# Reciprocal square root in 8 VectorE steps in place of 11, in an attention and feed-forward kernel on eight cores

## The chip, the cores and the metric

The kernel runs on one Trainium2 chip, on 8 cores at once, with no exchange between them. The time of a run is that of its slowest core, in microseconds (us) of device time. TensorE (PE) does matrix products, VectorE (DVE), ScalarE (ACT) and GpSimd (POOL) work on elements, SyncE (SP) issues most transfers. Each engine runs its own list of instructions in order and waits on semaphores that others raise.

## The reference, cut to what matters

The input x has 4096 rows of 256. It is normalised by row, and then two branches read it; their results are added to x.

```python
xn = layernorm(x)                       # (x - mean) / sqrt(var + 1e-5)
x = x + global_attention(xn)            # 16 heads of 16, all 4096 keys, gated weights
      + two_local_layers(xn)            # 8 heads of 64, windows of 128

def layer(x):                           # of the local branch, twice
    q, k, v = split(shift_token(x) @ wqkv)
    q = q / max(norm(q), 1e-12) * qs    # by head, k alike
    q, k = rotary_xpos(q, k)
    x = x + local_attention(q, k, v) @ wo
    h = shift_token(x)
    h = (h - mean) / sqrt(var + 1e-5) * lg + lb
    a, g = split(h @ w1 + b1)
    return x + (a * gelu(g)) @ w2 + b2
```

Three places need a reciprocal square root: the first layernorm, the norms of q and k, and the layernorm inside a layer.

## The kernel before, in words

A core owns 512 rows of the result. It reads all 4096 rows, in 8 chunks of 512, because the global attention needs every key.

**Chunks** (`normalised`, L1303 and on, `split`, `chunk_transposed`). For each chunk VectorE takes the statistics of the rows, computes the reciprocal root of the variance on 128x4 values, and normalises four tiles (L1322). TensorE transposes them (L687) and makes keys (L966) and values (L973). VectorE splits the keys into bf16 parts (L1329, L1332, L1334), which go to memory and come back later in the layout of the scores. ScalarE issues the load of chunk c + 2 once TensorE has transposed chunk c.

**Phases.** After the chunks there are five phases of 32 slots. Phase 0 only finds the largest score of each query of the first head group: TensorE computes scores in bf16 (L710) into PSUM and VectorE reduces them (L1349, 1.2 us each), 64 reductions a head group. Phases 1 to 4 each take the real scores of one group (L732), their exponentials on ScalarE (L1082) and the products with the values (L744), while the maxima of the next group go on until phase 3. At the end of a phase the maxima are split into three bf16 parts (`max_split`, L1361 to L1367), and SyncE moves these into a row of the queries (L483); TensorE can't start the next phase's scores before that. In the phases 2 to 4 the accumulated heads are also copied, transposed and divided (`heads_out`, L1385, L1387); in the last phase TensorE waits for this before the third score of slot 2.

**Local layers.** The two local layers work on 7 tiles of up to two windows. A tile is a list of steps, and a fixed table places the steps into the chunks and slots, so each engine interleaves them with the global work in an order written out beforehand. Within a slot there are four quarters; VectorE reduces a pending maximum between them. In a tile VectorE sums squares (`squares`, L1408), takes the reciprocal root of the 32 sums of a row (`norms`, L1418 and `rsqrt`), and multiplies q by it (`q_over_norms`, L1430); GpSimd computes the rotation before that (L621, L627) and multiplies k by the root (L636). After the local attention, `normed_stats` takes statistics, the reciprocal root of 128x2 variances, and `normed` writes the normalised rows (L1474, L1475), which TensorE transposes (L880).

**The reciprocal root** (`rsqrt`, L1277 to L1301). VectorE has 20 of them: 8 for the chunks (128x4 values), 7 for the norms (128x32) and 5 inside the layers (128x2). Each starts from a guess made of the number's bits: a shift by one (L1295), then a constant minus it (L1296); three rounds of Newton's iteration of three multiplies follow (L1298 to L1300). Every step needs the one before, and waits for it by the semaphore `v_rsq`. After a step, `between(step)` may put one pending maximum into the chain: `in_chain` does so after the steps 3, 6 and 9, where one is pending.

Of the kernel before, what the change touches and what calls it, by code (L numbers as in the profile page):

```python
# [24 lines left out]
ALU, ACT, AX = mybir.AluOpType, mybir.ActivationFunctionType, mybir.AxisListType  # L25
# [5 lines left out]
LN_EPS = 1e-5  # L31
# [31 lines left out]
ST = 2 * WIN  # L63
PAIRS = LH // 2
MASKED = -1e30
RSQRT_GUESS, RSQRT_STEPS = 0x5F3759DF, 11
BF16_ONE = 0x3F80
BACK = 3
NWIN = BACK + QW
# [190 lines left out]
def build(nc, a, out):  # L260
    ctx = ExitStack()
    with ctx:
# [51 lines left out]
        ss = sb("ss", [P, 2 * 2 * LH])  # L314
# [13 lines left out]
        mv = sb("mv", [P, 4, 2])  # L328
        var = sb("var", [P, 4])
# [936 lines left out]
        def _(dve):  # L1266
            v = nc.vector
# [9 lines left out]
            def rsqrt(y, x, t, between=lambda step: None, done=None):  # L1277

                nonlocal rsqrt_calls
                last = RSQRT_STEPS if done is None else RSQRT_STEPS - 1  # L1280
                before, steps = rsqrt_calls, 0
                rsqrt_calls += last

                def then(ins):
                    nonlocal steps
                    steps += 1
                    if steps > last:
                        ins.then_inc(done, 1)
                        return
                    ins.then_inc(v_rsq, 1)  # L1290
                    between(steps)
                    dve.wait_ge(v_rsq, before + steps)

                yi, xi = y.bitcast(I32), x.bitcast(I32)
                then(v.tensor_scalar(yi, xi, 1, None, ALU.logical_shift_right))  # L1295
                then(v.tensor_scalar(yi, yi, -1, RSQRT_GUESS, ALU.mult, ALU.add))  # L1296
                for _ in range(3):
                    then(v.scalar_tensor_tensor(t, y, -0.5, y, ALU.mult, ALU.mult))  # L1298
                    then(v.tensor_tensor(t, t, x, ALU.mult))
                    then(v.scalar_tensor_tensor(y, t, 1.5, y, ALU.add, ALU.mult))  # L1300
                assert steps == RSQRT_STEPS  # L1301


            def normalised(c):
                dve.wait_ge(d_x[c % 2], (c // 2 + 1) * 16)
                for w in range(QW):
                    ins = v.bn_stats(stats[:, w, 0, :], xc[:, c % 2, w, :])
                ins.then_inc(v_link, 1)
                dve.wait_ge(v_link, c * 3 + 1)
                for w in range(QW):  # L1310
                    ins = v.bn_aggr(mv[:, w, :], stats[:, w, 0, :])
                ins.then_inc(v_link, 1)
                dve.wait_ge(v_link, c * 3 + 2)
                v.tensor_scalar(var[:], mv[:, :, 1], LN_EPS, None, ALU.add).then_inc(v_link, 1)
                dve.wait_ge(v_link, c * 3 + 3)
                rsqrt(rstd[:], var[:], newton[:, 0:4])
                after(dve, t_xT, c - 1)
                if c == 2:
                    dve.wait_ge(g_xs, 1)
                dst = x_state[:, BACK:NWIN, :] if c == 1 else xn[:, c % 2]  # L1320
                for w in range(QW):
                    ins = v.tensor_scalar(dst[:, w, :], xc[:, c % 2, w, :], mv[:, w, 0:1], rstd[:, w:w + 1], ALU.subtract, ALU.mult)  # L1322
                ins.then_inc(v_xn, 1)
# [91 lines left out]

            def norms(t, between):
                dve.wait_ge(v_ss, WIN0[t + 1])
                v.tensor_scalar(ss[:], ss[:], 1e-24, None, ALU.max).then_inc(v_rn, 1)  # L1418
                dve.wait_ge(v_rn, 2 * t + 1)
                after(dve, g_qkr, WIN0[t])  # L1420
                rsqrt(rn[:], ss[:], newton[:], between, v_rn)
# [32 lines left out]
            def normed_stats(t, between):  # L1454
                f = FFN0[t]
                dve.wait_ge(v_x1, X10[t] + 1)
                dve.wait_ge(t_sh, f + 1)
                for w in range(2):
                    v.bn_stats(stats[:, w, 0, :], x1[:, 1 + w, 0:P])
                    ins = v.bn_stats(stats[:, w, 1, :], ps[:, F1, w * P:w * P + P])  # L1460
                ins.then_inc(v_st, 1)
                between(0)
                dve.wait_ge(v_st, f + 1)
                for w in range(2):
                    ins = v.bn_aggr(mv[:, w, :], stats[:, w, :, :].rearrange("p t s -> p (t s)"))
                ins.then_inc(v_mv, 1)
                dve.wait_ge(v_mv, f + 1)
                v.tensor_scalar(var[:, 0:2], mv[:, 0:2, 1], LN_EPS, None, ALU.add).then_inc(v_rs, 1)
                dve.wait_ge(v_rs, f + 1)
                rsqrt(rstd[:, 0:2], var[:, 0:2], newton[:, 0:2], between)  # L1470

# [104 lines left out]
            for s in range(SLOTS):  # L1576
# [4 lines left out]
                def reduced(n):  # L1581
                    for _ in range(min(n, len(left))):
                        max_reduced(phase, left.pop(0))
# [8 lines left out]
                if phase and jt % KQT == SPREAD_AT and hg * KQ + jt // KQT + 1 < NHG * KQ:  # L1592
                    values_spread(hg * KQ + jt // KQT + 1)
                local_steps = steps_in_slot(s)
                in_chain = lambda step: reduced(1) if step in (3, 6, 9) else None
                if phase:
                    take(local_steps, [0], in_chain)
                    reduced(1)
# [104 lines left out]
```

## Time and profile before

| What | Value |
|---|---|
| three timed runs, median | 918.37 us |
| lowest and highest of them | 911.89 and 922.75 us |
| the profiled execution, its own time | 914.16 us |
| its span, slowest core (4) | 912.4 us |
| PE busy | 757.4 us, 83% |
| DVE busy | 558.0 us, 61%, 942 instructions |
| ACT busy | 465.2 us, 51% |
| POOL busy | 157.5 us, 17% |

The span runs from the first to the last instruction of a core. A row of a timeline gives the start and the duration in us, the engine, the source line, the operation, what is written from what, the shape, how many were merged into the row, and in brackets how long the engine stood idle before it and what ended that. PEclk is the granted clock of TensorE, 1.00 for 2.4 GHz and 0.50 for 1.2 GHz.

### The profile page before, as it was taken

The numbers are of one execution on the slowest core, as the hardware profiler recorded it, in microseconds if no ns is written. First come the engines' busy times: TensorE is split into PE (matmuls) and PEld (weight loads), VectorE is DVE, ScalarE is ACT, GpSimd is POOL, SyncE is SP. The second block draws the span as 40 slices with busy tenths as digits, with TensorE's granted clock in tenths as the row PEclk, the third lists the DMA queues.
The fourth block names the chain that finished last, engine by engine and source line by source line (L and its number), as shares of the span: only waits on it lengthen the run. The fifth ranks groups of instructions, "written<-read, shape, count | busy, mean of one in ns | idle before, by whom it ended". The sixth has DMA issues, their size and how long they took to land.

```text
span 912.4 us, 10788 instructions; the slowest of 8 cores (894.3 to 912.4 us)
## 1 busy us (share of the span) xinstructions
PE 757.4 (83%) x3750; PEld 316.5 (35%) x3750; DVE 558.0 (61%) x942; ACT 465.2 (51%) x977; POOL 157.5 (17%) x172
## 2 busy tenths in 40 slices
PE   3686977785878986999879788878998899899988
PEld 2344543541344321333423122213333433333434
DVE  6688678769754568765554767676677563521201
ACT  1223334131444643776563445556764565788682
POOL 4102332023220023111002211231111002411000
PEclk9988889797798997999999969998999999999999
DMA  8965447600330300636414030645303020430000
GB/s 192 303 167 136 96 146 142 110 1 8 51 59 0 43 5 0 133 50 87 102 62 78 0 58 1 81 60 98 47 1 47 1 36 7 88 47 2 1 0 24
DMA packets 37085, 58.59 MB, mean 64 GB/s; under 512 B 6375, under 2 KB 25191, under 8 KB 35747
## 3 DMA queue, kind: packets, MB, share of 16 engines
q1 hardware_dynamic: 31798, 43.87, 25.5%
q0 software_dynamic: 2064, 10.88, 4.5%
q10 hardware_dynamic: 3168, 3.15, 1.2%
q8 instruction: 30, 0.49, 0.2%
q14 instruction: 25, 0.20, 0.1%
HBM read 46.03 MB, written 11.80 MB: 63 GB/s over the span
## 4 chain that ended last, share of the span: by engine, by line
PE 61%; DVE 22%; ACT 7%; issue 5%; DMA 4%; SPq 0%; POOL 0%; DVEq 0%; ACTq 0%; POOLq 0%
PE ps L744 12%; PE ps L732 10%; DVE maxima L1349 10%; PE ps L710 8%; PE ps L796 6%; PE ps L898 6%; DMA k_stage<-in_x 3%; ACT arena L1082 3%; PE ps L911 3%; PE ps L831 3%; PE ps L866 2%; PE ps L857 2%; PE ps L814 2%; DVE newton L1298 2%; PE ps L966 1%
## 5 line engine op out<-in xcount | busy, mean ns | idle before, releaser
L1349 DVE TENSOR_REDUCE maxima<-ps 128x2 f32<-128x1024 f32 x256 | 311.9, 1223 | 163.1 <-PE ps L710 162.3
L1082 ACT ACTIVATE arena<-ps 128x512 f32<-128x512 f32 x512 | 276.7, 600 | 209.9 <-PE ps L732 208.8
L732 PE MATMUL ps<-q_stage,k_stage 99*128 99x512 bf16 x512 | 167.0, 403 | 25.6 <-ACT arena L1082 15.0
L710 PE MATMUL ps<-k_max,q_max 64*128 64x512 bf16 x512 | 106.0, 413 | 59.5 <-DVE maxima L1349 58.2
L744 PE MATMUL ps<-arena,v_stage 128*32 128x512 f32 x1024 | 141.8, 627 | 0.0
L732 PEld LDWEIGHTS ps<-q_stage,k_stage 99*128 99x128 bf16 x512 | 36.4, 98 | 181.8 <-ACT arena L1082 99.0
L621 POOL TENSOR_TENSOR arena<-arena,tab 128x256 f32<-128x256 f32 x48 | 34.4, 746 | 322.2 <-issue 184.3
L796 PE MATMUL ps<-wqkv,xT 128*128 128x512 f32 x148 | 76.2, 641 | 7.1 <-issue 2.4
L710 PEld LDWEIGHTS ps<-k_max,q_max 64*128 64x128 bf16 x512 | 24.6, 94 | 165.4 <-DVE maxima L1349 126.6
L655 POOL TENSOR_TENSOR e_sb<-e_sb,rsum 128x512 f32<-128x512 f32 x38 | 39.5, 1040 | 185.9 <-DVE rsum L1441 185.9
L898 PE MATMUL ps<-e_sb,w 128*128 128x256 f32 (+3 forms) x240 | 59.9, 392 | 2.0 <-ACT e_sb L1141 2.0
L966 PE MATMUL ps<-arena 128*128 128x512 f32 x72 | 40.3, 692 | 12.6 <-DVE k_stage L1329 10.5
L1118 ACT ACTIVATE e_sb<-ps,nmax 128x256 f32<-128x256 f32 x76 | 35.5, 478 | 25.5 <-DVE nmax L1435 25.5
L898 PEld LDWEIGHTS ps<-e_sb,w 128*128 128x128 f32 (+1 forms) x240 | 42.3, 193 | 17.8 <-issue 6.9
L1068 ACT ACTIVATE arena<-ps 128x1024 f32<-128x1024 f32 (+1 forms) x29 | 25.5, 882 | 39.3 <-PE ps L687 24.0
L831 PE MATMUL ps<-kT,qT 128*128 128x512 f32 (+1 forms) x88 | 40.7, 613 | 0.0
L796 PEld LDWEIGHTS ps<-wqkv,xT 128*128 128x128 f32 x148 | 27.6, 199 | 34.4 <-issue 33.4
L1435 DVE TENSOR_REDUCE nmax<-ps 128x2 f32<-128x512 f32 x38 | 26.1, 688 | 20.7 <-PE ps L831 20.7
L744 PEld LDWEIGHTS ps<-arena,v_stage 128*32 128x32 f32 x1024 | 20.4, 109 | 38.1 <-issue 22.8
L911 PE MATMUL ps<-w,arena 128*128 128x256 f32 (+3 forms) x120 | 32.4, 401 | 0.0
L973 PE MATMUL ps<-arena 128*128 128x256 f32 x128 | 30.6, 382 | 0.0
L627 POOL TENSOR_TENSOR arena<-arena,tab 128x512 f32<-128x512 f32 x24 | 30.2, 1277 | 0.9 <-PE ps L911 0.9
(135 smaller groups left out, 765.8 us busy)
## 6 DMA issues: line engine op xcount, KB each, us to landing
k_stage<-k_parts SPq DMA_DIRECT2D x96, 128.0 KB, 5.5
k_parts<-k_stage SPq DMA_DIRECT2D x16, 384.0 KB, 4.4
k_max<-k_parts SPq DMA_DIRECT2D x48, 128.0 KB, 6.2
v_in<-v_tiles SPq DMA_DIRECT2D x16, 256.0 KB, 5.9
k_stage<-in_x ACTq DMA_DIRECT2D x6, 512.0 KB, 7.7
wqkv<-in_wqkv POOLq DMA_DIRECT2D x2, 1536.0 KB, 12.8
w<-in_w POOLq DMA_DIRECT2D x2, 1364.0 KB, 10.7
v_tiles<-v_in SPq DMA_DIRECT2D x4, 512.0 KB, 6.3
```

The lines of the kernel that those rows point to most:

```text
L655: g.tensor_tensor(e_sb[:, u % 2], e_sb[:, u % 2], rsum[:, u % 2].unsqueeze(2).to_broadcast([P, 2, ST]), ALU.mult).then_inc(g_en, 1)
L710: ins = mm(ps[:, bank + rg, :], q_max[r, hg % 2, hp, w * P:w * P + P], k_max[r, hp, ch * CQ:ch * CQ + CQ], start=True, stop=True)
L732: mm(ps[:, score_bank(hg, jt, h), :], k_stage[0:KALL, k % RING, h, at:at + P], q_stage[0:KALL, hg % 2, h, :], start=True, stop=True).then_ ...
L744: ins = mm(ps[VE * h:VE * h + VE, ACC, :], v_stage[:, k % 2, jt % KQT, VE * h:VE * h + VE], probs[:, e % PROBS, :], start=(jt == 0), stop= ...
L796: ins = mm(ps[:, F0 + b, :], (xT0, xT1)[kk][:, i * P:i * P + P], wqkv[:, kk, b * INNER:(b + 1) * INNER], start=(kk == 0), stop=(kk == 1))
L831: ins = mm(o, qT[:, i, p, P - n:P], kT[:, p, :, i:i + 2, :], start=False, stop=True)
L898: ins = mm(ps[0:k, F0 + (2 * p + j) % 3, (m % 2) * ST + lo:(m % 2) * ST + ST], w1[:, kk, at:at + k], hT[:, kk, lo:], start=(kk == 0), stop ...
L911: ins = mm(ps[lo:P, F2, w * D:w * D + D], uT[0:k, m, w * P + lo:w * P + P], w2[0:k, m, :], start=(m == 0), stop=(m == MT - 1))
L966: ins = mm(ps[:, split_bank(s), :], wT[:, kk, at:at + P], xnT[:, c % 2, kk, :], start=(kk == 0), stop=(kk == 1))
L1082: nc.scalar.activation(probs[:, e % PROBS, :], ps[:, score_bank(hg, jt, h), :], ACT.Exp).then_inc(a_exp, 1)
L1118: ins = nc.scalar.activation(e_sb[:, u % 2, j, :], ps[:, F0, j * ST:j * ST + ST], ACT.Exp, bias=nmax[:, u % 2, j:j + 1], accum_out=esum[:, ...
L1349: v.tensor_reduce(maxima[:].rearrange("p (r x) c -> p r x c", r=2)[:, :, hp * QW + w, ch:ch + 1], ps[:, bank:bank + 2, :], AX.X, ALU.max). ...
```

## The change

The guess is made by one instruction: the bits, read as an integer, times -0.5, plus the constant. One Newton step of three multiplies follows, and then a third-order step of four: with the argument scaled by 64/9 the plain Newton result y is about 3/8 of the wanted root, and y (t t - 10/3 t + 5) with t = y y x brings both the factor and the precision. The scale is put into the instruction that adds epsilon or takes the maximum with 1e-24. The places at which a pending maximum may be taken into the chain become 2, 4 and 6.

```diff
-RSQRT_GUESS, RSQRT_STEPS = 0x5F3759DF, 11
+RSQRT_GUESS, RSQRT_STEPS, RSQRT_SCALE = float(0x5F3759DF), 8, 64.0 / 9.0
...
-                then(v.tensor_scalar(yi, xi, 1, None, ALU.logical_shift_right))
-                then(v.tensor_scalar(yi, yi, -1, RSQRT_GUESS, ALU.mult, ALU.add))
-                for _ in range(3):
-                    then(v.scalar_tensor_tensor(t, y, -0.5, y, ALU.mult, ALU.mult))
-                    then(v.tensor_tensor(t, t, x, ALU.mult))
-                    then(v.scalar_tensor_tensor(y, t, 1.5, y, ALU.add, ALU.mult))
+                then(v.tensor_scalar(yi, xi, -0.5, RSQRT_GUESS, ALU.mult, ALU.add))
+                then(v.scalar_tensor_tensor(t, y, -0.5, y, ALU.mult, ALU.mult))
+                then(v.tensor_tensor(t, t, x, ALU.mult))
+                then(v.scalar_tensor_tensor(y, t, 1.5, y, ALU.add, ALU.mult))
+                then(v.tensor_tensor(t, y, x, ALU.mult))
+                then(v.tensor_tensor(t, t, y, ALU.mult))
+                then(v.scalar_tensor_tensor(t, t, -10.0 / 3.0, t, ALU.add, ALU.mult))
+                then(v.scalar_tensor_tensor(y, t, 5.0, y, ALU.add, ALU.mult))
...
-                v.tensor_scalar(var[:], mv[:, :, 1], LN_EPS, None, ALU.add).then_inc(v_link, 1)
+                v.tensor_scalar(var[:], mv[:, :, 1], LN_EPS, RSQRT_SCALE, ALU.add, ALU.mult).then_inc(v_link, 1)
...
-                v.tensor_scalar(ss[:], ss[:], 1e-24, None, ALU.max).then_inc(v_rn, 1)
+                v.tensor_scalar(ss[:], ss[:], 1e-24, RSQRT_SCALE, ALU.max, ALU.mult).then_inc(v_rn, 1)
...
-                v.tensor_scalar(var[:, 0:2], mv[:, 0:2, 1], LN_EPS, None, ALU.add).then_inc(v_rs, 1)
+                v.tensor_scalar(var[:, 0:2], mv[:, 0:2, 1], LN_EPS, RSQRT_SCALE, ALU.add, ALU.mult).then_inc(v_rs, 1)
...
-                in_chain = lambda step: reduced(1) if step in (3, 6, 9) else None
+                in_chain = lambda step: reduced(1) if step in (2, 4, 6) else None
```

## Rows read from the trace of the kernel before

**Rows 1.** Spans and granted clock of the cores: the slowest and the fastest.

```profile
core 4: 912.4 us, clock 0.927
...
core 6: 894.3 us, clock 0.946
```

**Rows 2.** Chain of work that ended last, by engine, core 4.

```profile
PE 61%; DVE 22%; ACT 7%; issue 5%; DMA 4%; SPq 0%; POOL 0%; DVEq 0%; ACTq 0%; POOLq 0%
```

**Rows 3.** Steps of the roots by line and tile: count, ns least/median/most, starts, shapes.

```profile
L1296 DVE TENSOR_SCALAR rstd<-rstd x13: 169/170/170, 6.5 to 854.9; 128x4 int32<-128x4 int32 x8, 128x2 int32<-128x2 int32 x5
L1296 DVE TENSOR_SCALAR rn<-rn x7: 181/654/1192, 76.5 to 781.3; 128x32 int32<-128x32 int32 x7
...
L1299 DVE TENSOR_TENSOR newton<-newton,ss x21: 191/192/649, 76.9 to 786.9; 128x32 f32<-128x32 f32 x21
```

**Rows 4.** Timeline of all engines, 340 to 360 us.

```profile
345.57 2.82 POOL L621 TENSOR_TENSOR arena<-arena,tab 128x256 f32<-128x256 f32 x4 [20.89 <-ACT arena L1068]
...
348.35 2.49 POOL L627 TENSOR_TENSOR arena<-arena,tab 128x512 f32<-128x512 f32 x2
...
349.70 1.19 DVE L1298 SCALAR_TENSOR_TENSOR newton<-rn 128x32 f32<-128x32 f32 x1
...
353.21 0.61 PE L710 MATMUL ps<-k_max,q_max 64*128 64x512 bf16 x2 [5.01 <-DVE maxima L1349]
```

**Rows 5.** Timeline of PE, 40 to 136 us.

```profile
48.72 5.49 PE L966 MATMUL ps<-arena 128*128 128x512 f32 x8 [10.52 <-DVE k_stage L1329]
...
87.88 1.12 PE L814 MATMUL ps<-mats,arena 128*128 128x128 f32 x4 [7.29 <-POOL arena L636]
...
128.67 1.97 PE L814 MATMUL ps<-mats,arena 128*128 128x128 f32 x8 [5.03 <-DVE arena L1430]
```

**Rows 6.** Timeline of DVE, chunk 3's root: its first step and what follows it.

```profile
44.50 0.17 DVE L1295 TENSOR_SCALAR rstd<-var 128x4 int32<-128x4 int32 x1
...
46.68 1.38 DVE L1322 TENSOR_SCALAR q_stage<-k_stage,mv,rstd 128x256 f32<-128x256 f32 x4
```

**Rows 7.** Load of x: chunk 3's in the chain, and all six issues (median).

```profile
24.44 17.98 DMA k_stage<-in_x
...
k_stage<-in_x ACTq DMA_DIRECT2D x6, 512.0 KB, 7.7
```

**Rows 8.** Timeline of PE behind four more roots: 167, 214, 272, 704 us.

```profile
171.37 1.12 PE L880 MATMUL ps<-mats,hn 128*128 128x128 f32 x4 [2.10 <-DVE hn L1475]
...
219.73 0.61 PE L710 MATMUL ps<-k_max,q_max 64*128 64x512 bf16 x2 [5.37 <-DVE maxima L1349]
...
276.45 0.61 PE L710 MATMUL ps<-k_max,q_max 64*128 64x512 bf16 x2 [3.28 <-DVE maxima L1349]
...
709.67 0.39 PE L710 MATMUL ps<-k_max,q_max 64*128 64x512 bf16 x2 [2.26 <-DVE maxima L1349]
```

**Rows 9.** Timeline of all engines, 600 to 624 us.

```profile
608.10 1.21 DVE L1300 SCALAR_TENSOR_TENSOR rn<-newton,rn 128x32 f32<-128x32 f32 x1
...
610.80 0.19 DVE L1300 SCALAR_TENSOR_TENSOR rn<-newton,rn 128x32 f32<-128x32 f32 x1
...
611.53 0.66 DVE L1365 CAST m_parts<-m_rest 16x128 bf16<-16x128 f32 x1
...
615.47 1.00 PE L732 MATMUL ps<-q_stage,k_stage 99*128 99x512 bf16 x2 [3.82 <-DMA q_stage<-m_parts]
```

**Rows 10.** Timeline of all engines, 774 to 794 us.

```profile
785.63 1.20 DVE L1298 SCALAR_TENSOR_TENSOR newton<-rn 128x32 f32<-128x32 f32 x1
...
787.49 0.43 DVE L1387 TENSOR_TENSOR attn_sb<-ps,den 128x256 f32<-128x256 f32 x1
...
788.01 1.02 PE L732 MATMUL ps<-q_stage,k_stage 99*128 99x512 bf16 x4 [1.81 <-issue]
```

**Rows 11.** Windows: length, busy us (count) of PE, PEld, DVE, ACT, POOL; PEclk; DMA.

```profile
352.70:366.40 13.70, 11.15 (x37) 1.65 (x37) 8.22 (x8) 4.23 (x8) 3.29 (x5) 0.50 0.02 3
...
216.20:240.10 23.90, 15.39 (x48) 6.22 (x48) 19.51 (x29) 5.43 (x15) 4.07 (x5) 0.50 0.34 55
```

## The prediction, made before the change was run

> **What bounds the kernel now.** I began with the list of cores: core 4 is the slowest, core 6 is 18 us ahead, and the others lie between; the time is that of the slowest core [rows 1]. The chain of waits on core 4 puts 61% on TensorE (PE), 22% on VectorE (DVE), 7% on ScalarE, 5% on issue [rows 2]. TensorE runs one program in one order, and many of its stalls end when VectorE has done something. So the question for each of the 20 reciprocal square roots is whether TensorE stands still behind it. The groups by line and tile give the price of a step: 0.170 us for the integer guess on 128x4 values, and for 128x32 values a median of 0.192 us (multiply) but 0.654 us (second integer step), with single steps up to 1.192 us [rows 3]. The timeline explains the long ones. At 345.6 GpSimd (POOL) starts four products of about 0.7 us and at 348.35 two of 1.25 us, and in that stretch each VectorE step ends about when a GpSimd product ends; the step at 349.70 takes 1.19 us, and the steps after the burst are short again. TensorE waits 5.01 us, until 353.21 [rows 4]. I then read TensorE's timeline over the chunks at the start [rows 5] and at each further root.
>
> **What the change removes.** Per root three steps go: the shift and two of the Newton multiplies. The factor 64/9 rides in a tensor_scalar that is there anyway. A step of the layernorm roots costs (46.68 - 44.50)/11 = 0.198 us from start to start [rows 6], so three cost 0.59 us. A 128x32 step costs 0.192 us plus the same gap of some 0.035 us, so three cost 0.68 us.
>
> Two operations are new in form. The guess multiplies an integer by -0.5 and adds a float constant; L1296 multiplies and adds on the same integers in 0.170 us [rows 3], so I add 0 us. Bounds: no faster than a free step (-0.17 us, if it vanished) and no slower than the longest unblocked 128x32 step, 0.192 us, so +0.02 us a root. The second operation on L1314, L1418 and L1468 is treated in the same way: 0 us. Together the bounds are -3.4 and +0.4 us over 20 roots; I take 0, as L1296 is the nearest row.
>
> **Where it lies on the path.** The root's shorter length counts only where the end waits.
>
> *Chunks, 42 to 91 us.* VectorE gets chunk 3 at 42.4, and TensorE starts only at 48.72, 10.52 us idle: 0.59 us off [rows 5]. From there TensorE is busy to 64, so chunk 4's root is hidden by it: 0. Then TensorE waits 7.29 us up to 87.88, for a product of GpSimd that follows VectorE [rows 5]; VectorE has no idle time in between, and in it lie chunk 5's root, the first tile's norms and chunk 6's root: 0.59 + 0.68 + 0.59 = 1.86 us. Chunk 7's root lies beside TensorE at work: 0. Chunk 0's is followed by a wait for a weight load: 0. Chunk 1's releases the load of chunk 3's x, which takes 17.98 us in this place against a median of 7.7 us [rows 7]; between 0 and 0.6 us, I take 0, since a load that takes twice its usual time is not ended by its issue.
>
> *Second tile's norms, 121 us.* TensorE waits 5.03 us until 128.67 [rows 5]. GpSimd blocks the first steps, and the removed ones are the short ones at the end: 0.68 us.
>
> *Roots in the phases where TensorE stalls right behind.* At 167 and 704 (L1474/L1475 follow, TensorE resumes at 171.37 and 709.67) and at 272 (resumes at 276.45): three times 0.59 = 1.77 us. At 214 (5.37 us stall), at 346 (5.01 us) and once more at 519 with the same pattern: three times 0.68 = 2.04 us [rows 4, 8]. In these three GpSimd's burst ends before the root does, so it is again unblocked steps that go: the six blocked ones stay. Three blocked steps would be worth 2 us (at 0.654) to 3.6 us (at 1.19) a root; the three free ones are not.
>
> *Third-phase hand-over, 605 us.* Here the first three steps ran before GpSimd began. With 8 steps the chain ends with the step that took 1.21 us from 608.10, at 609.31 instead of 610.99: 1.68 us off. But the max parts follow, and L1365, which took 0.66 us, would now meet GpSimd's last product. So between 0 and 1.68 us; I take 1.2. It is the way to the row transfer on which TensorE waits 3.82 us, until 615.47 [rows 9].
>
> *Last phase, 781 us.* The same pattern: the step before the one at 785.63 becomes the last, and what goes is that blocked step of 1.20 us and two free ones, 1.20 + 2 x 0.227 + a gap = 1.68 us. The head division L1387 comes right behind the root and reads PSUM, and TensorE's stall of 1.81 us ends 0.09 us after it [rows 10]. Between 0 and 1.68 us (below zero nothing, as no step was added); I take 1.6.
>
> At 436 and 855 TensorE has scores and values to do through the whole root: 0 us. There the cover costs 0.59 us each if it were gone.
>
> Sum: 0.59 + 1.86 + 0.68 + 1.77 + 2.04 + 1.2 + 1.6 = 9.7 us, all of it stall time of TensorE. The profiled execution took 914.16 us (span 912.4), and so would take 904.4. The median of the three timed runs stands 4.2 us higher, at 918.37, so the same step puts the median at 908.7 us.
>
> **In-chain maxima.** The positions 3, 6, 9 become 2, 4, 6. Only the roots at 167 and 704 carry a maximum, each one; it comes 0.2 us earlier, and TensorE is by then already idle for it. Nothing is queued behind it that was not before. 0 us.
>
> **A rule weighed.** Blocked steps: the rows show multiplies with two tensors, too, stretched to 1.19 us [rows 4]. The Trainium skill, "Advanced Engine Details and Errata", VectorE Performance Modes, says the second Vector SBUF port is shared with GpSimd, and that GpSimd instructions and 2-port Vector instructions block each other. Read to the letter, two-tensor steps would pass and only the integer steps be held. A root inside a burst would then lose one held step and two free ones, 0.654 + 2 x 0.227 = 1.1 us, an estimate, and the three places 3.3 us; the rows disagree, and by them it is 2.04.
>
> **Rivals.**
>
> *Half of it is absorbed (0.25).* Something else is due just behind: L1365, L1430 or L1322 now meet the GpSimd product that a root step met before, or a PSUM copy is late next. For it: L1365, a cast of 128 values a row, took 0.66 us at 611.53 [rows 9]. Against: most stalls are 2 to 7 us long, and 0.6 us is little of them. If each of the three big places (1.86, 1.2, 1.6) gives a third and the small ones two thirds, the gain is 1.6 + 3.4 = 5 us: 913.4 us.
>
> *The clock gives something back (0.18).* After the stall at 346 the granted clock is 0.50 (1.2 GHz) for 13.7 us, with TensorE busy 11.15 us in it; after that at 214 it is 0.50 for 23.9 us, busy 15.39 us [rows 11]. A shorter stall may leave the clock at 2.4 GHz. One stretch such as the first, avoided, gives at most 11.15/2 = 5.6 us, and none at all where VectorE sets the pace (8.22 us busy there). With 5.6 us: 903.1 us. The Trainium skill, "TensorE: Matmul & The Clock Gate", Part 1, says that the throttled state is the default and activity releases it, which is the direction of this rival. Against: a stall of 5.01 us becomes 4.33, and that of 3.28 us is followed by slow matmuls as well (0.61 us at 276.45 [rows 8]).
>
> *Chunk 3's load comes later (0.05).* Slower. The place is 24 to 42 us: the load is issued up to 0.6 us earlier, into the weight loads. It takes 10.3 us more than the median load now [rows 7]; if it lost that much again, the run would be 10.3 - 9.7 = 0.6 us longer: 919.0 us. It decides from 9.7 us of added delay. Against: an earlier issue has no reason to land later, and 0.6 us is small against 18 us. Core 6 shows the size that early differences can have, 18 us over the run [rows 1].
>
> *The change does not do what it says (0.02).* If the shorter polynomial needed its saved steps elsewhere, or the roots ran as long as now: 918.4 us.
>
> **How the numbers follow.** Forecast 0.50, at 908.7, with 904 to 912 around it from the bounds of the two blocked places and of the guess. Absorbed 0.25 at 913.4, clock 0.18 at 903.1, late load 0.05 at 919.0, no effect 0.02. About 1% (9.2 us) is what a measurement of this kernel can tell from no change. The forecast sits just beyond it, and its half falls slightly more often beyond than inside: 0.28 of 0.50; with the clock case 0.18 and a little of the absorbed one, 0.48 for faster. Slower by over 1% needs the late load at twice its price: 0.03. The rest, 0.49, is within 1%. The range runs from 900, a clock case with half a stretch more, to 915.5, an absorbed case a little worse than priced.
>
> **What would show it.** Each root has 8 steps, 128x4 ones 1.55 us long. TensorE's wait before 87.88 falls from 7.29 to about 5.4 us, those of 5.01 and 5.37 us to 4.3 and 4.7, that of 3.28 to 2.7, that of 3.82 to under 3, and the one of 1.81 all but goes. VectorE's busy time falls by 10 to 15 us, with the integer step at L1296 at 0.17 us when unblocked. Wrong would be: a stall that keeps its length with another releaser; a guess far over 0.2 us; VectorE steps behind the roots that grow by what the roots lost; or stretches at clock 0.50 that lengthen.

## The result, and the profile after

The kernel before took 919.8 us in the median of four runs, the changed one 901.77 us (901.28 to 904.62): 0.985 of it, with an interval of 0.981 to 0.990. Run again later, beside other runs of the kernel before, it took 902.11 us: 0.9844 (0.9817 to 0.9871). The second ratio is the narrower one; of the 916.9 us beside which it was taken it is 14.3 us, with 11.8 to 16.8 as its interval. The prediction had 9.7 us and a range that reached to 18 us, so the time lies inside the range and beyond its middle; it is 6.9 us below the forecast of 908.7, outside the 904 to 912 us that stood around it, and nearest to the 903.1 us of the clock rival.

The profiled execution took 901.84 us, its span 900.0 us on the slowest core. The root itself stands on L1295 to L1302, and the lines behind it are two further down (L1322 is L1324).

List of cores, after, the slowest and the fastest (span, mean granted clock); it answers to [rows 1]:

```profile
core 2: 900.0 us, clock 0.932
...
core 6: 888.5 us, clock 0.944
```

Chain of waits by engine, after, core 2; it answers to [rows 2]:

```profile
PE 61%; DVE 21%; ACT 8%; issue 5%; DMA 4%; SPq 0%; POOL 0%; ACTq 0%; DVEq 0%; POOLq 0%
```

Groups of the root's steps by tile, after (count, ns least/median/most, starts, shapes); they answer to [rows 3]:

```profile
L1295 DVE TENSOR_SCALAR rstd<-var x13: 169/170/171, 8.3 to 842.6; 128x4 int32<-128x4 int32 x8, 128x2 int32<-128x2 int32 x5
...
L1295 DVE TENSOR_SCALAR rn<-ss x7: 181/583/1185, 74.3 to 771.9; 128x32 int32<-128x32 int32 x7
...
L1299 DVE TENSOR_TENSOR newton<-rn,ss x7: 191/647/1189, 75.2 to 773.2; 128x32 f32<-128x32 f32 x7
...
L1302 DVE SCALAR_TENSOR_TENSOR rn<-newton,rn x7: 191/192/1200, 75.8 to 775.2; 128x32 f32<-128x32 f32 x7
```

The one-instruction guess on integers with a factor of -0.5 costs 0.170 us, what the shift and the subtraction cost each before. On 128x32 values the least is 0.181 us, and the last step (L1302) is mostly short, at 0.192 us, while the middle ones (L1299) are mostly long, at 0.647 us. VectorE is busy 545.8 us against 558.0 us, with 882 instructions against 942: 60 fewer, three for each of 20 roots.

Now the stalls. Timeline of TensorE, after, core 2 (start, duration, then in brackets the idle time ahead of the row and what ended it); it answers to [rows 5]:

```profile
47.94 6.43 PE L966 MATMUL ps<-arena 128*128 128x512 f32 x8 [11.52 <-DVE k_stage L1331]
...
84.59 1.12 PE L814 MATMUL ps<-mats,arena 128*128 128x128 f32 x4 [4.49 <-POOL arena L636]
...
123.50 1.97 PE L814 MATMUL ps<-mats,arena 128*128 128x128 f32 x8 [4.35 <-DVE arena L1432]
```

The stall of 7.29 us became 4.49 us, 0.9 us less than the 5.4 us that I had expected. That of 5.03 us became 4.35 us. The long one at 48 us is the wait for chunk 3's x and differs from core to core by when that load lands.

Behind the roots in the phases, the same view further on; it answers to [rows 8]:

```profile
165.39 1.12 PE L880 MATMUL ps<-mats,hn 128*128 128x128 f32 x4 [1.71 <-DVE hn L1477]
...
213.17 0.61 PE L710 MATMUL ps<-k_max,q_max 64*128 64x512 bf16 x2 [4.70 <-DVE maxima L1351]
...
700.36 0.39 PE L710 MATMUL ps<-k_max,q_max 64*128 64x512 bf16 x2 [1.87 <-DVE maxima L1351]
```

5.37 us became 4.70 us, 2.10 us became 1.71 us and 2.26 us became 1.87 us. In the latter two places an earlier stall in the same root shrank as well. At the root at 272 us the stall has two lengths: before, 3.28 us on six cores and 2.4 to 2.5 us on two; after, 2.68 us on four and 1.83 us on four, core 2 among them. Either length is 0.6 us shorter. The same view, after, core 0:

```profile
263.75 0.61 PE L710 MATMUL ps<-k_max,q_max 64*128 64x512 bf16 x2 [2.68 <-DVE maxima L1351]
```

Timeline of all engines around the norms at 339 us, after; it answers to [rows 4]:

```profile
338.75 2.82 POOL L621 TENSOR_TENSOR arena<-arena,tab 128x256 f32<-128x256 f32 x4 [20.90 <-ACT arena L1068]
...
341.53 2.48 POOL L627 TENSOR_TENSOR arena<-arena,tab 128x512 f32<-128x512 f32 x2
341.65 1.19 DVE L1299 TENSOR_TENSOR newton<-rn,ss 128x32 f32<-128x32 f32 x1
342.87 1.18 DVE L1300 TENSOR_TENSOR newton<-newton,rn 128x32 f32<-128x32 f32 x1
...
344.31 0.19 DVE L1302 SCALAR_TENSOR_TENSOR rn<-newton,rn 128x32 f32<-128x32 f32 x1
...
345.70 0.61 PE L710 MATMUL ps<-k_max,q_max 64*128 64x512 bf16 x2 [4.33 <-DVE maxima L1351]
```

The root starts with GpSimd's burst, and six of its steps last as long as GpSimd's six products, as before; the two behind the burst take 0.19 us. So three free steps went, and TensorE's stall fell from 5.01 to 4.33 us: 0.68 us, as worked out.

### The profile page after: what moved, and what is told of

Same layout as the page of the kernel before. It is cut to its first block, busy times and chain, and to the rows that moved or that the text cites. A ratio compares the mean times of both kernels' runs of the same rounds, so it can differ in the third digit from the quotient of the medians.

```text
span 900.0 us, 10728 instructions; the slowest of 8 cores (888.5 to 900.0 us)
## 1 busy us (share of the span) xinstructions
PE 754.8 (84%) x3750; PEld 316.3 (35%) x3750; DVE 545.8 (61%) x882; ACT 464.8 (52%) x977; POOL 157.6 (18%) x172
## 4 chain that ended last, share of the span: by engine, by line
PE 61%; DVE 21%; ACT 8%; issue 5%; DMA 4%; SPq 0%; POOL 0%; ACTq 0%; DVEq 0%; POOLq 0%
PE ps L744 12%; PE ps L732 11%; DVE maxima L1351 10%; PE ps L710 8%; PE ps L898 6%; PE ps L796 6%; ACT arena L1082 4%; DMA k_stage<-in_x 4%; PE ps L911 3%; PE ps L831 2%; PE ps L866 2%; PE ps L857 2%; PE ps L966 2%; PE ps L814 2%; PE ps L841 1%
## 6 DMA issues: line engine op xcount, KB each, us to landing
wqkv<-in_wqkv POOLq DMA_DIRECT2D x2, 1536.0 KB, 12.4
```

## The experiments

The time is that of the slowest core, and the cores of one run differ by some 12 us, so beside each ratio I use a second measure from the profiled executions: on each core I take the starts of the roots' first steps, and from them the length of three stretches, and of the eight cores the median. The first stretch runs from chunk 3's root to the second tile's norms (44 to 121 us on core 4 before), the second from there to the layer root at 272 us, the third from there to the end. The last column is the time in the second stretch at a granted clock of 0.50, again the median of the cores.

```
                              first   second  third    clock 0.50 in second
before                        75.7    145.9   641.1    27.3
only the chunks' roots        73.6    150.6   640.8    44.4
only the norms' roots         75.5    146.0   637.5    30.7
only the layers' roots        76.2    148.3   638.3    32.7
norms and layers              75.9    147.0   634.5    32.4
chunks and norms              72.3    145.2   637.9    28.8
all (the change)              72.4    146.7   635.5    34.1
all (the change), once more   72.3    146.8   634.1    34.1
new form, 11 steps            76.1    145.9   640.5    27.3
new form, 14 steps            78.4    149.1   648.4    37.5
5 steps                       68.4    146.2   626.4    37.5
```

The profiled executions of the norms alone and of norms and layers hold two cores each that ran at a granted clock of 0.81 for part of the first two stretches; that is not in the last column, and the last section comes back to it. My terms, sorted in the same way, are 2.45 us (0.59 + 1.86) in the first stretch, 1.95 us (0.68 at 121, 0.59 at 167, 0.68 at 214) in the second and 5.34 us (0.59 + 0.68 + 0.68 + 1.2 + 0.59 + 1.6) in the third.

### The new form with the old number of steps

```diff
+                then(v.tensor_tensor(t, y, x, ALU.mult))
+                then(v.tensor_tensor(t, y, x, ALU.mult))
+                then(v.tensor_tensor(t, y, x, ALU.mult))
                 then(v.tensor_tensor(t, y, x, ALU.mult))
```

The same multiply is done four times over, so that a root has 11 steps again; maxima go in after the steps 3, 6 and 9.

> The new polynomial with 11 steps: one multiply of the third-order step is done four times over, and the maxima may come in after steps 3, 6 and 9. Theory A (the count of steps is all): the time of the kernel before, ratio 0.997 to 1.003. Rival D (the new guess, the scaled argument or another order of operations saves time by itself): faster than before by 0.5% or more.

Measured: 917.77 us, 1.0038 (1.0005 to 1.0072) of the kernel before, a little over the 1.003 that I had allowed. In four of the ten executions counted, two neighbouring cores had a mean granted clock of 0.906 to 0.914 and were the slowest (920.13 to 922.11 us); the kernel before has such a pair in three of 24. Without these executions the medians are 914.08 and 913.9 us, and the stretches agree with those before within 0.6 us. Timeline of TensorE, this kernel:

```profile
87.02 1.12 PE L814 MATMUL ps<-mats,arena 128*128 128x128 f32 x4 [7.27 <-POOL arena L636]
...
790.53 1.02 PE L732 MATMUL ps<-q_stage,k_stage 99*128 99x512 bf16 x4 [1.81 <-issue]
```

7.27 and 1.81 us stand where 7.29 and 1.81 us stood [rows 5, 10]. So it isn't the guess, the other polynomial or the scaled argument that gives time; it is the number of steps.

### One kind of root alone

In each of three kernels one kind has the new form with 8 steps and the others keep the old form with 11 (with their maxima after the same products as in the kernel before).

```diff
-                rsqrt(rstd[:], var[:], newton[:, 0:4])
+                rsqrt(rstd[:], var[:], newton[:, 0:4], short=True)
```

That, with the scale in the instruction that adds epsilon, is the edit for the chunks.

> Only the 8 roots of the chunks take 8 steps; the norms and the layers' roots keep 11. Theory A (the gain is the sum of TensorE's shortened stalls, kind by kind): chunk 3, 5 and 6 count, 0.59 us each, and about 1 us more where the work behind chunk 5's root no longer meets GpSimd; 2 to 3 us, ratio about 0.997. Theory B (chunk 1's shorter root issues chunk 3's load ahead of the weight loads, and that is much of the 13.7 us measured): 6 us or more from this kernel alone, ratio 0.993 or less, with chunk 3's root starting near 35 us, not 44, on more of the cores.

Measured: 914.08 us, 1.0005 (0.9977 to 1.0033).

> Only the 7 roots of the norms (128x32) take 8 steps. Theory A: 0.68 us each for tiles 0 to 3 and 519 us, about 0.5 us at the hand-over at 605 us and 1.6 us in the last phase: 5 to 6 us, ratio about 0.994, and TensorE's wait before the last phase's third score gone. Theory B: nothing before 71 us changes, so 5 us at most and less if a later wait takes it up.

Measured: 913.04 us, 0.9954 (0.9917 to 0.9991).

> Only the 5 roots inside the layers (128x2) take 8 steps. Theory A: three of them stand in front of a waiting TensorE, 0.59 us each: 1.8 us, ratio about 0.998, within what can be told from no change. Theory C (the shorter stalls keep the clock at 2.4 GHz): the stall at 272 us falls from 3.28 to 2.7 us and the slow stretch behind it goes, up to 3 us more, ratio 0.995.

Measured: 912.22 us, 0.9969 (0.9933 to 1.0004).

Of 915.49 us these are +0.5, -4.2 and -2.8 us: together -6.5 us, where the whole change gave 14.3 us. Some of that gap is no matter of the parts. In five of the nine executions behind the norms' number two neighbouring cores had a mean granted clock of 0.912 to 0.915 and were the slowest (912.45 to 914.2 us); the other four took 905.47 to 907.06 us. Such pairs are more frequent here than in the kernel before (three of 24), and the whole change has none in nine; whether the norms' edit calls them up or the chip did, on which these four kernels ran and the later ones didn't, isn't shown. Without such executions, three of the chunks' among them, the medians lie 1.2, 7.6 and 2.8 us below the 913.9 us of the kernel before: 11.6 us, where the whole change gives 13.1 us in the same measure (914.98 to 901.88). On the core in the middle of the eight the three give 1.0, 6.3 and 1.0 us, the whole 11.0 us. So one to three us are left that the parts lack, no more than such a sum is uncertain by. The table shows where they may lie: the third stretch gains 3.6 us by the norms and 2.8 us by the layers and nothing by the chunks, and the first gains 2.1 us by the chunks. The chunks' trace has the gain, too. Timeline of TensorE, chunks alone, core 6 (a line number is one higher here):

```profile
84.39 1.12 PE L815 MATMUL ps<-mats,arena 128*128 128x128 f32 x4 [5.18 <-POOL arena L637]
...
125.26 1.97 PE L815 MATMUL ps<-mats,arena 128*128 128x128 f32 x8 [5.05 <-DVE arena L1442]
```

The first stall is 2.11 us shorter than 7.29 us; the second, behind a norms root that this kernel left alone, is as before. But the second stretch, in which chunks have no part, is 4.7 us longer. Windows of the same piece of the program, from the root at 167 us to the norms at 214 us (length; busy us and count of PE, PEld, DVE, ACT, POOL; granted clock; DMA). Before, core 0:

```profile
162.33:207.47 45.14, 36.14 (x148) 18.36 (x148) 36.24 (x54) 14.37 (x29) 8.08 (x11) 0.92 0.09 18
```

Before, core 4:

```profile
166.90:214.09 47.19, 38.42 (x148) 19.20 (x148) 36.25 (x54) 14.39 (x29) 8.09 (x11) 0.86 0.16 28
```

Chunks alone, core 2, this piece and the next one (to the root at 272 us):

```profile
159.26:206.50 47.24, 38.46 (x148) 19.18 (x148) 36.26 (x55) 14.38 (x29) 8.12 (x11) 0.86 0.09 16
206.50:264.01 57.51, 42.24 (x209) 20.24 (x207) 43.85 (x70) 19.45 (x59) 16.28 (x16) 0.79 0.29 46
```

One program, the same counts of instructions, the same busy time of VectorE, ScalarE and GpSimd: 45.14 us at a mean clock of 0.92, 47.19 us at 0.86. In the kernel before one core of eight, the slowest, had the long form of both pieces; with the chunks shortened alone six cores of eight had it. So what the chunks gave was lost to the clock behind stalls that the edit had not touched. In the changed kernel five of eight cores still have the long form of the first piece (46.7 to 46.9 us, where the others have 44.5), and six in its repeated run. Why these stalls are followed by a short slow stretch on one core and by a long one on another, the runs don't show: TensorE resumes 4.5 us behind the first step of the root at 167 us on all of them, after a stall of 2.32 or 2.10 us.

### Two kinds together

```diff
-                v.tensor_scalar(var[:], mv[:, :, 1], LN_EPS, RSQRT_SCALE, ALU.add, ALU.mult).then_inc(v_link, 1)
+                v.tensor_scalar(var[:], mv[:, :, 1], LN_EPS, None, ALU.add).then_inc(v_link, 1)
```

This (and 11 steps in the call below it) puts the chunks back; norms and layers stay short.

> Norms and layer roots in 8 steps, the chunks' roots still in 11. If the kinds add up, their single gains of 4.2 us (0.9954) and 2.8 us (0.9969) give 7 us, ratio 0.992 to 0.993, and the chunks' part in the whole change, which was nothing by itself, is worth 7 us here (0.985 to 0.992). If the clock makes the difference (shorter stalls in a row of places keep it up more than one alone), the ratio is near the whole change's, 0.985 to 0.989, with 108 to 112 us of slow clock per core where the kernel before has 117.

Measured: 905.01 us, 0.9907 (0.9886 to 0.9929), 8.5 us of 914.15. The third stretch gains 6.6 us, as the two single kinds do together (3.6 + 2.8). The ratio lies between the two forecasts, a little nearer to the sum. The time at a clock of 0.50 is 115 us in the median of the cores that had no 0.81 in the first stretches, over what I had expected by the clock theory.

The other pair leaves the layers at 11 steps:

> The chunks' and the norms' roots in 8 steps, the layers' still in 11. If the kinds add up: 0 and 4.2 us, ratio 0.995. If the chunks' 2.7 us, which their trace showed up to the first attention tiles and which slower clock behind the first layer's root took back there, come out once the norms' roots are short too: 7 us, ratio 0.992, and the stretches from the first norms of the attention on to the third layer take no more than in the kernel before.

Measured: 902.51 us, 0.9872 (0.9851 to 0.9894), 11.7 us of 914.15. The first stretch gains 3.4 us, the third 3.2 us, and the second 0.7 us, where the chunks alone had lost 4.7 us in it. So what the chunks give comes out where the norms' stalls are shorter too. The chunks' part in the whole change is some 6 us by the ratios (0.9907 to 0.9844) and 2.9 us by the two times (905.01 to 902.11), by themselves they give 0 to 1 us, and each of these is uncertain by 2 to 3 us. The stretches are the firmer ground: the first gains 2.1 to 3.5 us by the chunks in every combination, and the second, 4.7 us longer with the chunks alone and 0.7 us shorter here, makes the difference.

### Fourteen steps, and five

```diff
-RSQRT_GUESS, RSQRT_STEPS, RSQRT_SCALE = float(0x5F3759DF), 8, 64.0 / 9.0
+RSQRT_GUESS, RSQRT_STEPS, RSQRT_SCALE = float(0x5F3759DF), 14, 64.0 / 9.0
```

> The changed form of the root, lengthened: its multiply of the second step is done seven times over, so a root has 14 steps where the kernel before has 11 and the changed one 8. Theory (TensorE waits out the roots' steps at some ten places of the second half and of chunks 3 to 7): what three steps fewer gave is lost again by three more, TensorE's stalls at these places grow by 0.6 to 0.7 us each where a step is free and by up to 1.7 where GpSimd holds the two-tensor steps; 9 to 14 us slower than the kernel before, ratio 1.010 to 1.016. Rival (the gain of the change is mostly of the granted clock, which fell out well by chance): the time goes by less than 4 us, ratio under 1.005, or the slow stretches of the clock change by over 15 us per core one way or the other.

Measured: 921.75 us, 1.0085 (1.0063 to 1.0106): 7.8 us, less than the theory's least 9 and clearly more than the rival's 4. (The maxima go in after the steps 3, 6 and 9 again.) The time at a clock of 0.50 rose, 133 us in the median core against 117 before, so the rival's other sign shows as well. Timeline of TensorE, 14 steps:

```profile
90.27 1.11 PE L814 MATMUL ps<-mats,arena 128*128 128x128 f32 x4 [9.27 <-POOL arena L636]
...
130.45 1.97 PE L814 MATMUL ps<-mats,arena 128*128 128x128 f32 x8 [5.71 <-DVE arena L1438]
...
795.14 1.02 PE L732 MATMUL ps<-q_stage,k_stage 99*128 99x512 bf16 x4 [2.49 <-issue]
```

+1.98, +0.68 and +0.68 us against [rows 5, 10]: three free steps at each root on the way, and for the first of the three places three roots. The core in the middle of the eight went from 905.7 to 918.3 us (median over the runs), 12.6 us, the slowest only by 8.0: here all cores lie within 5 us of each other in the profiled execution, while the kernel before has a straggler of its own.

In the other direction, five steps: the guess and the third-order step, with the Newton step left out, so that a root is less exact; the maxima go in after the steps 2, 3 and 4.

```diff
-                then(v.scalar_tensor_tensor(t, y, -0.5, y, ALU.mult, ALU.mult))
-                then(v.tensor_tensor(t, t, x, ALU.mult))
-                then(v.scalar_tensor_tensor(y, t, 1.5, y, ALU.add, ALU.mult))
```

> The Newton step is left out as well, so a root has 5 steps and is less exact. Theory A: chunks and layers give 0.59 us at six places again; at 346, 519 and 605 us three steps held by GpSimd now lie after its last product or fall away, so 1 to 1.7 us each; tiles 0 to 2 give 0.68 each; the last phase nothing, as its stall is gone. 8 to 10 us below the changed kernel, ratio 0.975 to before. Rival (the next wait takes over): 3 us or less below the changed kernel, TensorE's stalls at 346 and 519 us staying above 4 us.

Measured: 887.19 us, 0.9687 (0.966 to 0.9713); 14.9 us less than the changed kernel, as much again as the first three steps gave and half as much again as the 8 to 10 us of theory A. Timeline of TensorE, five steps:

```profile
78.73 0.66 PE L814 MATMUL ps<-mats,arena 128*128 128x128 f32 x4 [2.71 <-POOL arena L636]
...
115.99 1.97 PE L814 MATMUL ps<-mats,arena 128*128 128x128 f32 x8 [3.67 <-DVE arena L1429]
...
336.67 0.61 PE L710 MATMUL ps<-k_max,q_max 64*128 64x512 bf16 x2 [2.65 <-DVE maxima L1348]
```

4.49 became 2.71 us and 4.35 became 3.67 us. At the norms at 340 us the stall fell from 4.33 to 2.65 us, 1.68 us for three steps: the last of the steps that GpSimd holds is now among those that go. At the hand-over the wait for the row transfer, 3.35 us in the changed kernel, is gone altogether, where theory A had 1 to 1.7 us for that place; that is some 2 of the 5 us that it lacked.

### The changed kernel again

Nothing is edited.

> The changed kernel again, in the same series as the next three. The single kinds gave 0, 4 and 3 us. Theory A (stalls add up): about 8 to 10 us faster than before, ratio 0.990. Theory C (the kinds don't add, as the stretches at 1.2 GHz behind the stalls get shorter only when all stalls are short): 12 to 14 us, ratio 0.986, with a mean clock above that of the kernel before.

Measured: 902.11 us, 0.9844 (0.9817 to 0.9871). It anchors the runs beside it. The mean granted clock is 0.939 against 0.933 in the kernel before, as theory C had it; but the single kinds from which both theories start were understated, as said above.

### Chunk 3's load

My slower rival was a later landing of chunk 3's x [rows 7]. It lands among GpSimd's loads of the weights; here these wait for chunk 3's x first (the count of 32 is reached by the second load into that buffer, which is chunk 3's, also where the expectation of the last of these runs names chunk 1's).

```diff
+            pool.wait_ge(d_x[1], 32)
             load_wo(0)
             load_w1(0)
             load_w2(0)
```

In the kernel before:

> The kernel before, but GpSimd waits for chunk 3's x before it issues the loads of wo, w1 and w2. If these loads hold chunk 3's x up, its root starts near 34 us on all cores and not near 44 us on seven of eight: 8 to 10 us faster, ratio 0.990. If TensorE or the later chunks take that up, under 3 us.

Measured: 911.03 us, 0.9943 (0.9918 to 0.9968), between the two forecasts. In the changed kernel:

> The changed kernel with the same later weight loads. If both gains add: 8 to 10 us below the changed kernel, ratio 0.976 to before, and about 10 us below the kernel before with late weights, which then is the change's worth without the load's play. If the shorter roots work by letting chunk 3's load go first, the gap between the two late kernels is under 6 us.

Measured: 900.12 us, 0.9815 (0.9776 to 0.9853), not told apart from 0.9844 without the edit. It is 10.9 us below the kernel before with the same later loads (11.7 us by the ratios), not under 6 us: so the shorter roots don't work by letting chunk 3's load go first. With five steps:

> Five steps to a root (guess, then the third-order step alone; the Newton step is left out, so a root is less exact) together with GpSimd's loads of wo, w1 and w2 put behind the arrival of chunk 1's x. If the two are independent: the five steps gave 28 us (0.9687 of the kernel before) and the later loads 2 us (from 902.1 to 900.1) beside the changed kernel, so 883 to 887 us, ratio 0.964 to 0.969. Rival (chunk 3's load, early or late, no longer matters where the root behind it is short, or the earlier chunks only wait later): as the five steps alone, 0.9687 within 0.002.

Measured: 885.64 us, 0.969 (0.9664 to 0.9716), as five steps alone; the two are not independent, or too small a sum to see.

Chunk 3's root does start earlier, on all cores: at 35.0 to 38.1 us where the kernel before has 35.1 to 44.5 (one core at 35.1, the rest from 41.3 on). But some of it is lost again before chunk 4's root: 17.7 us from one root to the other (median) against 14.8 before, 18.6 against 13.8 with five steps. In the chain of waits the load gives way to the store of an earlier chunk's key parts. Chain of waits, the changed kernel with later weights (start, length):

```profile
34.39 16.24 DMA k_parts<-k_stage
```

So the load of chunk 3 is a price of its own, 5.2 us of 916.9 by the first of these runs, and not one that the change touches: in the changed kernel the root starts at 34.1 to 45.1 us, near 35 us on three cores and in its repeated run on one, as before.

## Why the prediction came out as it did

**The mechanism held in the main, and the sum less well than the range.** It is the number of steps (11 in the new form: no gain), each step is paid at the places where TensorE stalls behind a root, and the price of a step is that of the start-to-start time: 0.59 us for three small ones and 0.68 us for three of 128x32, with 8 steps, with 14 and (save where GpSimd's burst is reached) with 5.

**Of the eight lengths that I said would show it, six came** (5.01, 5.37, 3.28 on half of the cores, 1.81 us, VectorE's 12 us, the guess at 0.17 us). Two were off, by terms that I had sized wrongly.

*Chunk 5's place, expected 5.4 us, came to 4.49 us.* The term 1.86 us had the three roots and nothing else. But the normalisation behind chunk 5's root had been running into GpSimd's first product. Timeline of VectorE and GpSimd before, core 4:

```profile
70.62 3.16 DVE L1322 TENSOR_SCALAR q_stage<-k_stage,mv,rstd 128x256 f32<-128x256 f32 x4
70.76 1.60 POOL L621 TENSOR_TENSOR arena<-arena,tab 128x256 f32<-128x256 f32 x2 [44.94 <-ACT arena L1068]
```

After, core 2:

```profile
69.33 0.16 DVE L1302 SCALAR_TENSOR_TENSOR rstd<-newton,rstd 128x4 f32<-128x4 f32 x1
69.53 1.79 DVE L1324 TENSOR_SCALAR q_stage<-k_stage,mv,rstd 128x256 f32<-128x256 f32 x4
70.26 1.65 POOL L621 TENSOR_TENSOR arena<-arena,tab 128x256 f32<-128x256 f32 x2 [43.66 <-ACT arena L1068]
```

The four products of L1322 took 3.16 us; they began 0.14 us ahead of GpSimd. Now they begin 0.73 us ahead, two of them are through (four take 1.38 us where GpSimd is idle [rows 6]), and all take 1.79 us: 1.37 us gained, of which the cast L1334 a little later gives 0.43 us back (0.86 us after, 0.43 before, now beside GpSimd's next product). Some 0.9 us is left at the stall. I had counted it as a cost that a shorter root may meet a burst, and not as a gain that it may get ahead of one.

*Chunk 4's root, expected 0, gave 0.6 us.* I took TensorE's work up to 64 us for its cover. But from chunk 4's root on VectorE has no idle time up to the stall that ends at 88 us, as I said of the next term alone; on such an engine each root counts, whatever TensorE does meanwhile. Between chunk 4's root and the end of that stall there are 29.1 us before (58.8 to 87.88, core 4) and 25.7 us after (58.9 to 84.59, core 2): 3.4 us for three chunk roots (1.77), one of the norms (0.68) and the 0.9 us above.

*The hand-over at 605 us, expected 1.2 us, gave 0.5 us.* The stall of 3.82 us fell to 3.35 us, not under 3. Timeline of all engines, after; it answers to [rows 9]:

```profile
598.94 1.20 DVE L1302 SCALAR_TENSOR_TENSOR rn<-newton,rn 128x32 f32<-128x32 f32 x1
...
600.68 0.72 DVE L1367 CAST m_parts<-m_rest 16x128 bf16<-16x128 f32 x1
601.29 1.03 POOL L636 TENSOR_TENSOR arena<-arena,rn 128x512 f32<-128x512 f32 x1
601.44 1.03 DVE L1369 TENSOR_TENSOR m_parts<-m_rest,m_parts 16x128 bf16<-16x128 f32 x1
602.50 2.20 SPq L483 DMA_DIRECT2D q_stage<-m_parts  x3
...
605.84 0.60 PE L732 MATMUL ps<-q_stage,k_stage 99*128 99x512 bf16 x2 [3.35 <-DMA q_stage<-m_parts]
```

The root does end with the step of 1.2 us, as worked out. I had seen that one of the max parts would meet GpSimd's last product. Two meet one: the cast meets that, and the last part (L1369, L1367 before) meets the product by the root (L636), which the earlier root has released earlier. It takes 1.03 us; before:

```profile
612.23 0.28 DVE L1367 TENSOR_TENSOR m_parts<-m_rest,m_parts 16x128 bf16<-16x128 f32 x1
```

Here the "absorbed" rival was right, as it was for the 0.43 us of the cast above.

*The last phase, expected 1.6 us, gave 1.7 us.* Timeline after; it answers to [rows 10]:

```profile
775.20 1.19 DVE L1302 SCALAR_TENSOR_TENSOR rn<-newton,rn 128x32 f32<-128x32 f32 x1
...
776.59 0.42 DVE L1389 TENSOR_TENSOR attn_sb<-ps,den 128x256 f32<-128x256 f32 x1
...
777.12 1.02 PE L732 MATMUL ps<-q_stage,k_stage 99*128 99x512 bf16 x4
```

The wait of 1.81 us is gone, as the row without brackets shows.

**The clock rival was right in part, and in both directions.** I gave it 0.18 as a gain. In the second stretch my 1.95 us did not come out on the middle core (145.9 to 146.7 and 146.8 us), though the stalls there shrank as said: the time at 1.2 GHz rose from 27.3 to 34.1 us. With the chunks alone the stretch grew by 4.7 us. The slow stretch that the rival named, behind the stall at 346 us, stays at 13.7 us on six of eight cores; the one behind 519 us is 13.7 us or more on seven cores before and 10.2 us on five after. Yet on the slowest core, which is the one that the time is taken from, it gave. From chunk 3's root to the end, core 4 before against core 2 after, that is 12.2 us of the 12.4 us between the spans: 4.3 us in the first stretch, 2.7 in the second and 5.1 in the third. The second was 150.9 us, with both pieces in the long form, and is 148.1 us. In the third, the last phase shows it best. Windows from the root at 781 us to that at 855, before, core 4:

```profile
781.06:854.72 73.66, 66.53 (x395) 25.95 (x394) 20.88 (x46) 57.79 (x136) 17.73 (x18) 0.98 0.17 32
```

After, core 2:

```profile
771.85:842.56 70.71, 64.98 (x395) 25.17 (x394) 20.20 (x42) 57.48 (x136) 18.13 (x18) 1.00 0.17 32
```

2.95 us shorter, of which the stall and what came with it is 1.7 us (the median of the cores); the rest is the stretch at a lower clock that core 4 had there and core 2 has not (0.98 against 1.00). On that pair, then: 9.7 us predicted, +0.6 for chunk 4's root, +0.9 for L1322, -0.7 for the hand-over, which is 10.5 us; the other 1.7 us are put down to the clock by what is left, and not shown term by term. (Chunk 3's 0.59 us is seen on the middle core, 14.75 to 14.16 us from its root to chunk 4's, but not on this pair, 14.30 and 14.56 us.)

This also says why 12 to 14 us and not 10: over all runs the core in the middle gained 11.0 us (906.9 to 895.9), close to the mended sum, and the slowest a little more. That closeness is in part luck. On the middle core the second stretch gave nothing of its 1.95 us and took 0.8 us more, the first gave 3.3 or 3.4 us where the mended terms are 3.95, and the third 5.6 and 7.1 us (two executions) where they are 4.6. What the first lacks is chunk 6's term: from its root to chunk 7's the middle core takes 18.2 us before and 18.2 and 18.3 us after. In the runs the clock lengthened one stretch by 4.7 us and shortened others by 1 to 2 us, as much as the largest terms of my sum.

**The rule on held steps.** Two-tensor steps are held by GpSimd's products here too (L1299 and L1300, 1.19 and 1.18 us at 341.65 and 342.87, 0.19 us when free), and so is L1369 with 16 partitions. The Trainium skill, "SBUF — State Buffer", Who interferes with whom, says that a VectorE instruction with two SBUF inputs contends with a GpSimd instruction that reads SBUF; the trace agrees, 0.19 against 1.19 us. The reading "to the letter" in the prediction is ruled out by this rule and by the rows alike. The same section has the reductions out of it, and the maxima, at 1.22 us beside GpSimd's work or not, show nothing against that.

## What to carry to other kernels

Price a step on a dependent chain by its start-to-start time, and count it at each place where the bound engine stalls behind the chain, and wherever the chain's own engine has no idle time up to such a stall, even if the bound engine is busy at that moment. For each instruction behind a shortened chain look at what the neighbour on the shared engine does then: a step earlier may meet a burst (0.7 us lost) or slip ahead of one (0.9 us won). Test such a change as a whole and not by its parts alone: where the clock falls behind stalls, a part's gain of 2 us can be lost elsewhere, as the chunks' was, and come out beside another part. And look at the granted clock of each core before adding up parts: pairs of cores at a lower clock hid nearly half of what the norms gave (4.2 us as counted, 7.6 us without them).

## What was not expected of the hardware

The same stretch of program, with the same stalls to 0.2 us, ran in one of two forms: 45.1 us with a granted clock of 0.92 or 47.2 us with 0.86. Which form a core has differs between cores of one execution and changes with an edit elsewhere. In that piece 6.9 us more at 1.2 GHz (13.7 against 6.8) cost 2.1 us, 0.3 us for each. With norms and layers alone, two neighbouring cores had a third level, 0.81, from 24 us to 185 us wherever they were not at 0.50. Windows, norms and layers, core 2 (the same columns):

```profile
126.00:160.00 34.00, 29.75 (x178) 16.03 (x176) 26.39 (x32) 11.62 (x35) 8.01 (x8) 0.81 0.73 153
```

From chunk 6's root to the second tile's norms these two took 41.1 us at a mean clock of 0.79, the others 37.5 to 38.7 us at 0.82 to 0.86; from there to the root at 167 us it was 47.7 us at 0.79 against 44.0 to 45.2 us at 0.92 to 0.96. So the lower clock cost 5 to 10% of such a stretch, and 4 to 18% of clock went with it. With the norms alone two other neighbours had the same level from 98 to 258 us, with a mean clock of 0.913 over the run, and were the slowest of their execution (911.6 and 912.0 us, the other six 899.0 to 902.8). Why pairs of cores fall to it, the runs don't show.

The Trainium skill, "TensorE: Matmul & The Clock Gate", What's actually happening, says that the default is throttled and activity releases it. Shorter stalls with less time at 0.50 agree (median core: 133 us with 14 steps, 117 with 11, 108 and 112 with 8, 105 with 5); 132 us with the chunks alone, where no stall had grown, does not follow from it by itself.
